# Casting GELU values on ScalarE, evicting results on VectorE, and b1 and beta carried by a constant row

## What was changed

- W1 no longer goes straight from its staging buffer to the scaled fp16 parts. TensorE first multiplies it with w_fold[e], a 128x128 fp32 matrix: diag(gamma) with its row 127 all -gamma[127], and its column 127 all beta (the last normalised value of a token is minus the sum of the others, so its weights are subtracted from theirs, and its place is free for a constant); a second fp32 matmul of one row adds b1 to row 127. ScalarE and VectorE read the product from PSUM.
- The last column of each scattered row is the constant 1 (high part) and 0 (low part), set once by GpSimd; the copies of the row cover 127 columns.
- GELU then needs no bias from a table of columns, and runs on 1024 columns (two PSUM banks) in one instruction. ScalarE also makes the fp16 high part; VectorE makes the low part as before, and does the weighted eviction of the down-projection in one instruction of 512 columns, where ScalarE did it in four of 128.

```diff
-        small_rows = sb("small_rows", [64, 128])
-        cols = sb("cols", [128, 64])
+        small_rows = sb("small_rows", [18, 128])
+        cols = sb("cols", [128, 18])
+        fold = sb("fold", [128, 128])
+        last_row = sb("last_row", [1, 128])
+        b1_row = sb("b1_row", [1, 2, H])
...
-        g_ws = sb("g_ws", [128, E])
+        w_fold = sb("w_fold", [128, E, 128])
...
-                             (small_rows[0:32, :], b1.rearrange("e (c p) -> (e c) p", p=128)),
-                             (small_rows[32:40, :], ln_g), (small_rows[40:48, :], ln_b),
-                             (small_rows[48:50, :], a.rearrange("(r p) o -> r (p o)", r=2)),
+                             (small_rows[0:8, :], ln_g), (small_rows[8:16, :], ln_b),
+                             (small_rows[16:18, :], a.rearrange("(r p) o -> r (p o)", r=2)),
...
-                if n >= 4 and n % 2 == 0:
-                    sp.wait_ge(s_b1_mm, n // 2 - 1)
                 if n % 2 == 0:
                     src, dst = W1[n // 2], w_stage[:, n % 4, :]
+                    sp.dma_start(b1_row[:, n // 2 % 2, :], b1[n // 2:n // 2 + 1, :]).then_inc(s_b1_in[n // 2 % 2], 16)
...
+            pool.memset(last_row[:, 127:128], 1.0).then_inc(s_const, 1)
+            pool.wait_ge(s_const, 16)
+            pool.affine_select(out=fold[:, :], in_=ident[:, :], compare_op=ALU.is_ge, fill=-1.0, base=126,
+                               pattern=[[0, 128]], channel_multiplier=-1).then_inc(s_const, 1)
+            hi, lo = (row_out[:, :, :, n * D // 2:(n + 1) * D // 2].bitcast(F16) for n in range(2))
+            pool.memset(hi[:, :, :, D - 1:D], 1.0)
+            pool.memset(lo[:, :, :, D - 1:D], 0.0).then_inc(s_row_set, 1)
+
+            pool.wait_ge(s_row_set, 1)
...
-                    act.wait_ge(s_cols, 2)
-                    act.wait_ge(s_w_staged, 16 * (2 * e + 1))
-                    act.activation(w1h[:, e * H:(e + 1) * H], w_stage[:, e % 2 * 2, :], ACT.Copy,
-                                   scale=g_ws[:, e:e + 1]).then_inc(s_w_hi, 1)
+                    act.wait_ge(s_w_fold_ps, e + 1)
+                    act.activation(w1h[:, e * H:(e + 1) * H], ps_w, ACT.Copy, scale=WS).then_inc(s_w_hi, 1)
...
-                    e = act.value_load(tabs[0:1, bass.ds(t + NT, 1)], min_val=0, max_val=E - 1)
-                    if since(t, 2):
-                        act.wait_ge(s_hid_lo, 2 * t - 2)
                     for half in range(2):
+                        v = slice(half * HC // 2, (half + 1) * HC // 2)
                         act.wait_ge(s_up_ps, 2 * t + (half + 1))
-                        act.nop(nofuse=True)
-                        for c in range(half * HC // 2, (half + 1) * HC // 2):
-                            last = act.activation(hid(q)[:, c, :], ps_up[:, c, :], ACT.Gelu,
-                                                  bias=b1c[:, bass.ds(e * HC + c, 1)], scale=1.0 / WS)
-                        last.then_inc(s_gelu, 1)
-                t, q = s, k % 2
-                if tile(t):
-                    act.wait_ge(s_down_ps, t + 1)
-                    act.wait_ge(s_sel, 3 * t + 3)
-                    r = k % YB
-                    if since(t, YB):
-                        act.wait_ge(s_y_out[r], (t - r) * (16 * TC // YB))
-                    for c in range(TC):
-                        last = act.activation(yw[:, r, c, :], ps_y(q)[:, c, :], ACT.Copy,
-                                              scale=w_sel[:, k, c:c + 1])
-                    last.then_inc(s_yw, 1)
+                        if since(t, 2):
+                            act.wait_ge(s_hid_lo, 2 * t + (half - 3))
+                        act.activation(hid(q)[:, v, :], ps_up[:, v, :], ACT.Gelu, scale=1.0 / WS).then_inc(s_gelu, 1)
+                        if since(t, 2) and half == 0:
+                            act.wait_ge(s_down_ps, t - 1)
+                        act.wait_ge(s_gelu, 2 * t + (half + 1))
+                        act.copy(hid_h(q)[:, v, :], hid(q)[:, v, :]).then_inc(s_hid_hi, 1)
...
-            dve.tensor_scalar(g_ws[:, :], cols[:, 32:40], WS, None, ALU.mult).then_inc(s_cols, 1)
+            FOLD = [128, E, 128]
+            dve.tensor_tensor(w_fold[:, :, :], spread(fold[:, :], FOLD, 1), spread(cols[:, 0:E], FOLD, 2),
+                              ALU.mult).then_inc(s_fold, 1)
+            dve.wait_ge(s_fold, 1)
+            dve.tensor_copy(w_fold[:, :, 127], cols[:, E:2 * E]).then_inc(s_fold, 1)
...
-                    dve.tensor_copy(hi, xn[:, q1, :, :]).then_inc(s_xn_hi, 1)
+                    dve.tensor_copy(hi[:, :, 0:D - 1], xn[:, q1, :, 0:D - 1]).then_inc(s_xn_hi, 1)
...
-                    dve.tensor_tensor(lo, xn[:, q1, :, :], hi, ALU.subtract).then_inc(s_xn_lo, 1)
+                    dve.tensor_tensor(lo[:, :, 0:D - 1], xn[:, q1, :, 0:D - 1], hi[:, :, 0:D - 1], ALU.subtract).then_inc(s_xn_lo, 1)
...
-                    dve.scalar_tensor_tensor(w1l[:, v], w_stage[:, e % 2 * 2, :], g_ws[:, e:e + 1], w1h[:, v],
-                                             ALU.mult, ALU.subtract).then_inc(s_w_lo, 1)
+                    dve.scalar_tensor_tensor(w1l[:, v], ps_w, WS, w1h[:, v], ALU.mult, ALU.subtract).then_inc(s_w_lo, 1)
...
-                    if e == E - 1:
-                        dve.wait_ge(s_b1_mm, E)
-                        dve.tensor_tensor(b1c[:, :], ps[:, 7, 256:256 + E * HC], cols[:, 0:E * HC], ALU.add).then_inc(s_b1c, 1)
...
-                        dve.wait_ge(s_gelu, 2 * t + (half + 1))
-                        dve.tensor_copy(hid_h(q)[:, v, :], hid(q)[:, v, :]).then_inc(s_hid_hi, 1)
                         dve.wait_ge(s_hid_hi, 2 * t + (half + 1))
                         dve.tensor_tensor(hid_l(q)[:, v, :], hid(q)[:, v, :], hid_h(q)[:, v, :],
                                           ALU.subtract).then_inc(s_hid_lo, 1)
+                t, q, r = s, k % 2, k % YB
+                if tile(t):
+                    dve.wait_ge(s_down_ps, t + 1)
+                    dve.wait_ge(s_sel, 3 * t + 3)
+                    if since(t, YB):
+                        dve.wait_ge(s_y_out[r], (t - r) * (16 * TC // YB))
+                    dve.tensor_tensor(yw[:, r, :, :], ps_y(q), spread(w_sel[:, k, :], [128, TC, D], 2), ALU.mult).then_inc(s_yw, 1)
...
+                    pe.wait_ge(s_b1_in[e % 2], 16 * (e // 2 + 1))
+                    if e == 0:
+                        pe.wait_ge(s_fold, 2)
+                    else:
+                        pe.wait_ge(s_w_lo, 2 * e - 1)
                     if e == E - 1:
                         pe.wait_ge(s_route, ROUTE)
-                    for c in range(HC):
-                        last = pe.matmul(ps[:, 7, 256 + e * HC + c:257 + e * HC + c], w_stage[:, e % 2 * 2, c * 128:(c + 1) * 128],
-                                         cols[:, 40 + e:41 + e], start=True, stop=True)
-                    last.then_inc(s_b1_mm, 1)
+                    pe.matmul(ps_w, w_fold[:, e, :], w_stage[:, e % 2 * 2, :], start=True, stop=False)
+                    pe.matmul(ps_w, last_row[:, :], b1_row[:, e % 2, :], start=False, stop=True).then_inc(s_w_fold_ps, 1)
```

More of the change, by code:

```diff
@@ L67, in program @@
         ps_r = ps[:, 7, 0:BLK * E].rearrange("p (b e) -> p b e", e=E)
+        ps_w = ps[:, 7, :]
         ident = sb("ident", [128, 128])
@@ L102, in program @@
         w2l = sb("w2l", [128, E * H], F16)
-        b1c = sb("b1c", [128, E * HC])
         b2_f = sb("b2_f", [1, E * D])
@@ L166, in program @@
         s_const = sem("s_const")
+        s_row_set = sem("s_row_set")
         s_w_rows = sem("s_w_rows")
@@ L178, in program @@
         s_w_lo = sem("s_w_lo")
-        s_b1_mm = sem("s_b1_mm")
-        s_b1c = sem("s_b1c")
+        s_b1_in = [sem(f"s_b1_in{n}") for n in range(2)]
+        s_w_fold_ps = sem("s_w_fold_ps")
+        s_fold = sem("s_fold")
         s_b2_parts = sem("s_b2_parts")
@@ L448, in _ @@
             for t, v in ((ident, 0.0), (tri_b, 1.0), (ones_b, 1.0), (ones2, 1.0), (ones_row, 1.0),
-                         (seen, 0.0), (zero8, 0.0)):
+                         (seen, 0.0), (zero8, 0.0), (last_row, 0.0)):
                 pool.memset(t[:, :], v).then_inc(s_const, 1)
@@ L457, in _ @@
             pool.iota(iota_i[:, 2 * E:], pattern=[[1, NT]], base=0, channel_multiplier=0).then_inc(s_const, 1)
-            pool.wait_ge(s_const, 14)
+            pool.wait_ge(s_const, 15)
             pool.affine_select(out=ident[:, :], in_=ident[:, :], compare_op=ALU.not_equal, fill=1.0, base=0,
@@ L601, in spread @@
                 return ap.unsqueeze(dim).to_broadcast(shape)
-            dve.wait_ge(s_const, 16)
+            dve.wait_ge(s_const, 19)
             dve.tensor_copy(rev[:, :], iota_i[:, 0:E])
@@ L607, in _ @@
             dve.tensor_copy(tile_no[:, :], iota_i[:, 2 * E:]).then_inc(s_prep, 1)
-            dve.wait_ge(s_w_rows, 16 * 9)
+            dve.wait_ge(s_w_rows, 16 * 8)
             prep = Chain(dve, s_prep, 1, 4)
@@ L623, in _ @@
             dve.wait_ge(s_cols_T, 1)
```

(15 more changed lines are left out.)

## The program it belongs to

```python
B, N, D, E, H = 128, 128, 128, 8, 512
x = x + gnn(layernorm(x), adj, W, a)              # masked attention in each of 128 graphs, elu
xt = x.reshape(B * N, D); z = layernorm(xt)
probs = softmax(z @ Wr + br)                      # 8 experts
top_p, top_idx = top_k(probs, 2); weights = top_p / top_p.sum(-1)
xn = (z - mean(z)) * rsqrt(var(z) + 1e-5)         # a second normalisation
xe = xn * ln_g[e] + ln_b[e]                       # gamma and beta of expert e
h = gelu(xe @ W1[e] + b1[e])                      # 512 hidden columns
y = h @ W2[e] + b2[e]
out = x + (weights * y[the two experts]).sum()
```

## The kernel as it stood

| | before |
|---|---|
| median of 3 runs | 979.17 us |
| profiled execution, its span | 981.2 us, 979.3 us |
| TensorE busy | 700.8 us (72%) |
| VectorE busy | 703.1 us (72%) |
| ScalarE busy | 524.1 us (54%) |
| GpSimd busy | 588.2 us (60%) |
| granted TensorE clock, mean | 0.85 |
| granted clock of the slice 24.5 to 49 us | 0.6 |
| bias products (L953) on the chain of waits | 1.50 us each, at 25.21, 35.71 and 48.28 us |
| loading weights' rows to VectorE's first group, on the chain | b_l L622 ends at 13.03 us, first group starts at 15.45 us |

### Profiler output for the unedited kernel

The page is one execution under the profiler, slowest core; times in us unless marked ns, Lnnn a source line. Parts: engine busy times, 40 slices in busy tenths (PEclk is TensorE's granted clock), DMA queues, the critical chain, the costliest instruction groups (busy, mean ns, idle before and its releaser), DMA issues.

```text
span 979.3 us, 23157 instructions
## 1 busy us (share of the span) xinstructions
PE 700.8 (72%) x6066; PEld 512.2 (52%) x6067; DVE 703.1 (72%) x2408; ACT 524.1 (54%) x1308; POOL 588.2 (60%) x560
## 2 busy tenths in 40 slices
PE   2888777676866675502999999999999999980000
PEld 2666666565755554400666666666666666660000
DVE  4489888887888889751777777777777777762554
ACT  1587676675767666301666666666666666650000
POOL 0003677666576667773577777877777777772000
PEclk9698788787789788555999999999999999995555
DMA  3315521111111111136343434343444343425998
GB/s 106 94 44 146 178 71 49 51 44 47 39 52 46 48 45 51 53 97 127 66 89 81 95 85 90 78 90 82 92 89 90 82 90 82 95 58 161 306 306 256
DMA packets 190431, 94.26 MB, mean 96 GB/s; under 512 B 122981, under 2 KB 181148, under 8 KB 190376
## 3 DMA queue, kind: packets, MB, share of 16 engines
q1 hardware_dynamic: 173096, 59.56, 25.6%
q0 software_dynamic: 17280, 34.13, 10.8%
HBM read 30.11 MB, written 46.74 MB: 78 GB/s over the span
## 4 chain that ended last, share of the span: by engine, by line
issue 30%; POOL 22%; PE 13%; DVE 13%; ACT 10%; DMA 9%; SPq 1%; ACTq 1%; POOLq 1%; DVEq 0%
POOL y_d L482 19%; DMA w1l<-y_d 6%; ACT arena L554 4%; PE ps L1009 4%; PE ps L943 3%; ACT arena L543 3%; POOL rows_d L472 3%; ACT arena L497 2%; PE ps L964 2%; PE ps L966 2%; DMA x<-in_x_dram 1%; DVE x L808 1%; DVE arena L745 1%; DVE x L923 1%; DVE x L925 1%
## 5 line engine op out<-in xcount | busy, mean ns | idle before, releaser
L482 POOL DMA_INDIRECT y_d<-yw,y_idx x284 | 328.7, 1157 | 107.8 <-issue 87.2
L472 POOL DMA_INDIRECT rows_d<-row_out,idx x256 | 257.2, 1005 | 191.7 <-issue 106.6
L580 ACT ACTIVATE arena<-ps,b1c 128x512 f32<-128x512 f32 x284 | 179.9, 684 | 54.4 <-PE ps L1055 48.4
L915 DVE TENSOR_TENSOR arena<-arena 128x1024 f16<-128x1024 f32 x142 | 174.0, 1225 | 4.9
L913 DVE CAST arena<-arena 128x1024 f16<-128x1024 f32 x142 | 106.2, 748 | 97.3 <-ACT arena L580 97.3
L1070 PE MATMUL ps<-w2h,arena 128*128 x2272 | 173.9, 219 | 0.0
L591 ACT ACTIVATE yw<-ps,w_sel 128x128 f32<-128x128 f32 x284 | 81.3, 368 | 131.7 <-PE ps L1070 131.7
L1070 PEld LDWEIGHTS ps<-w2h,arena 128*128 128x128 f16 x2272 | 136.0, 98 | 16.1 <-issue 16.1
L1053 PE MATMUL ps<-rT,w1h 128*128 128x512 f16 x284 | 109.0, 384 | 42.5 <-DMA rT<-rows_d 34.8
L943 PE MATMUL ps<-ident,arena 128*128 128x128 f32 x384 | 75.4, 329 | 62.0 <-ACT arena L554 28.7
L1070 PE MATMUL ps<-w2l,arena 128*128 x1136 | 109.8, 219 | 0.0
(11 more groups left out here) (167 smaller groups left out, 1111.3 us busy)
## 6 DMA issues: line engine op xcount, KB each, us to landing
x<-in_x_dram SPq DMA_DIRECT2D x16, 512.0 KB
w1h<-y_d SPq DMA_DIRECT2D x8, 1024.0 KB, 6.5
w1l<-y_d SPq DMA_DIRECT2D x8, 1024.0 KB, 7.1
out_dram<-x SPq DMA_DIRECT2D x16, 512.0 KB, 4.1
y_d<-yw,y_idx POOLq DMA_INDIRECT x284
w_stage<-in_L_ffn_W_dram SPq DMA_DIRECT2D x16, 256.0 KB, 2.6
rows_d<-row_out,idx POOLq DMA_INDIRECT x256, 2.3
rows_d<-pad SPq DMA_DIRECT2D x9, 264.0 KB, 4.4
```

The costliest lines, as they stand in the source:

```text
L472: pool.indirect_dma_start(rows_d[:, :], bass.IndirectOffsetOnAxis(ap=idx[:, kg, n:n + 1], axis=0), row_out[:, kg, n % GB, :], None).then_i ...
L482: pool.indirect_dma_start(y_d[:, :], bass.IndirectOffsetOnAxis(ap=y_idx[:, k, c:c + 1], axis=0), yw[:, k % YB, c, :], None, bounds_check=P ...
L580: last = act.activation(hid(q)[:, c, :], ps_up[:, c, :], ACT.Gelu, bias=b1c[:, bass.ds(e * HC + c, 1)], scale=1.0 / WS)
L915: dve.tensor_tensor(hid_l(q)[:, v, :], hid(q)[:, v, :], hid_h(q)[:, v, :], ALU.subtract).then_inc(s_hid_lo, 1)
```

## On the chip

The kernel needs nearly the same time, 0.47% more.

The changed kernel takes 984.18 us (median of 12 runs, 982.03 to 987.91) against 979.53 us for the kernel before (12 runs, 976.35 to 983.93). The ratio is 1.0047 with a 95% interval of 1.0027 to 1.0068: 4.6 us slower (2.6 to 6.7). 988 us was forecast.

The account below looks back on a forecast made before the run. The prediction took TensorE to bound the expert stage (305.08 of 310 us busy) and the attention stage's first slots to pay. It summed 5.8 + 2 + 1.2 + 1 = 10 us and forecast 988 us, range 979 to 997 us.

Parts of the forecast that it names:

- building w_fold costs 1.2 us on the chain: Before the attention stage's first group: VectorE builds w_fold, 1024 elements, in about 1.2 us on the chain of waits.
- three experts, with their products on the chain at the lower clock level, pay 1.9 us each, 5.8 us: Attention stage's first slots: two fp32 products of 1.71 us replace 1.50 us of one-column products, mostly at 0.6 clock.
- the later experts add 2 us: Attention stage's later slots: VectorE and ScalarE lead, but ScalarE's w1h now waits for the product; 2 us added.
- the tile period doesn't move; filling and draining cost 1 us: Expert stage: ScalarE's 4.4 us and VectorE stay under TensorE's 5.85 us a tile; GELU and cast taking turns adds 1 us.
- the 127-wide copies cost nothing: Row copies narrowed to 127 columns: counted as nothing, like the dropped bias load and small memsets.
- a clock lifted by the fold's products: Attention stage: TensorE's added work lifts its clock earlier, saving ten us, ending near 975 us; faster by over 0.3%: 0.10.
- The opposite theory, that the expert stage pays: Expert stage, theory 2 of the experiments: GELU and cast sharing one engine cost; exchange alone 3 to 5 us slower.

## Review

### Why the prediction was right in direction and too large

The forecast was 988 us, slower by 9; measured was 984.18 against 979.53 us, slower by 4.6.

**The main cause** is the fold of gamma, beta and b1 into W1 at the start of the kernel. With the fold taken out and the rest of the change kept the kernel took 970.0 us, 14.1 us less than with it; with the fold's two products done twice it took 1007.4 us, 23 us more. What the fold replaced, TensorE's one-column products, was worth 4.4 us (974.8 us without them, against 979.2). By the traces a net loss of about 7 us at the start meets a gain of about 2 us in the expert stage. The medians don't add up as neatly: 14.1 less 4.4 leaves 9.7 us for the start. Each of these medians is known to 2 or 3 us, and the 2.7 us beyond the traces' 7 are not placed.

**How the 7 us is made up.** Up to the first up-projection the two traces with the old start have 458.1 and 454.5 us, the two with the fold 460.9 and 465.9 us; the means are 7.1 us apart. The traces of all seven kernels, in stretches (us):

| kernel | to VectorE's first update of x1 | first to fifth | fifth to the first up-projection |
|---|---|---|---|
| before | 48.25 | 43.03 | 366.79 |
| only the expert stage's engines exchanged (old start) | 48.38 | 40.42 | 365.68 |
| changed | 50.98 | 43.52 | 366.35 |
| changed, engines as before (fold kept) | 53.72 | 43.52 | 368.69 |
| changed, without the fold | 43.14 | 40.46 | 364.55 |
| changed, the fold's products twice | 65.38 | 51.94 | 366.56 |
| before, without the one-column products | 40.72 | 40.40 | 370.46 |

Between old start and fold the means differ by 4.0, 1.8 and 1.3 us. The last stretch holds none of the fold's products, and over the seven traces it varies by 5.9 us, so the 1.3 us may be chance. With the 2.0 us of the expert stage (427.5 against 429.5 us) that makes 5.1 us, beside the 4.6 us measured. The two profiled executions alone would have said 0.8 us (980.1 against 979.3 us): the one of before happened to stay long at the lower clock level, its fp32 product of 512 columns still taking 1.71 us at 50 us, where the changed one's took 0.86 us at 43 us. With two traces on each side the 7 us are themselves an estimate. The stage behind the last scatter, the same code everywhere, took 90.5 to 94.2 us, another spread that one pair of traces can't see through.

**Step: "building w_fold costs 1.2 us on the chain".** Right: the copies behind it started at 16.49 us instead of 15.23, 1.3 us later.

**Step: "three experts, with their products on the chain at the lower clock level, pay 1.9 us each, 5.8 us".** This is the term that was mis-sized. At the lower level a pair costs even more than said, 3.7 to 4.1 us in place of 1.50 us of one-column products. But up to VectorE's first update of x1 the means are only 4.0 us apart, of which 1.3 is w_fold. So the first three experts paid 2.7 us together. The very first pair, 4.1 us long at 16.8 us, moved TensorE's next long step by about 1.0 us, as VectorE and ScalarE were preparing the first group meanwhile; and the third pair of the changed kernel met the rise of the clock and took 2.4 us. The last of the three products that the prediction charged, at 48.28 us, lies behind that update: in its slot the fold's two traces took 9.2 us and the old start's 11.3, still at the lower level, and 8.6 us. The prediction read the clock from one execution. In the kernel before TensorE leads only until it reaches its upper level, and of its 512-column products of the attention itself three ran at the lower level in the trace that the prediction had, one or two in the other three traces; at the upper level the pair takes 1.91 us.

**Step: "the later experts add 2 us".** A little low by the trace of the old start that was at the upper level throughout: with the fold the first to the fifth group took 43.52 us in both traces, there 40.42 us, 3.1 us for four experts, 0.8 each. (The other took 43.03 us, its first slot at the lower level.) A slot there is led by VectorE at 9.1 to 9.2 us; the pair lengthens TensorE's part past it and makes 9.85.

**Step: "the tile period doesn't move; filling and draining cost 1 us".** The instructions had the sizes forecast: the eviction took 684 ns (0.7 forecast) and a GELU or cast of 1024 columns 1.02 to 1.05 us (1.1 forecast). TensorE is still busy 305.9 of 310 us. From the first up-projection to the first down-projection it took 8.75 us instead of 9.45, and from the last down-projection to the last scatter 12.6 instead of 11.3: 0.6 us more in sum, near the forecast. But the 71 tiles between took 406.1 us instead of 408.7. That the stage gained 2 us where 1 us of loss was forecast is the second miss, of the same size as the first. What the prediction left out is GpSimd, which is as full as TensorE: its 284 scatters follow each other 0.30 us apart from the first to the last, so they set where the stage ends. They took 328.7 us before and 327.1 us after, and from the first to the last 414.9 and 413.1 us; that is 1.7 of the 2.0 us. TensorE reached its last down-projection 3.3 us sooner, but the last tile's scatters then started 4.9 us after its result was ready, where it had been 3.1. TensorE's own 2.6 us lie between the first matmul of a down-projection and the next up-projection: 2.69, 2.69, 2.75 and 3.13 us in the mean in the four slots of the loop, where it was 2.72, 2.69, 2.80 and 3.21. No wait for another engine is recorded there. Why these gaps and the scatters became shorter stays open.

**Step: "the 127-wide copies cost nothing".** Right: the copy of the high part took 420 ns at 4 x 127 columns, 418 at 4 x 128. The Trainium skill (VectorE: DVE Perf Modes, section "Mode 2×_2P — use both read ports for one tensor") asks an even count of the outermost dimension (or an odd one that is equal in source and destination), which stays 4 here, not of the row; the trace agrees, the length is the same.

**The rival, a clock lifted by the fold's products,** isn't borne out. The clock rose before 43 us in the changed kernel, but between 38 and 45 us too in a kernel with the old start, and in a kernel with the fold it hadn't at 44 us. The extremes point the other way: with the products twice it hadn't risen at 56 us, and in the kernels that had neither these products nor the one-column ones, or only lacked the latter, it had by 42 and by 33 us.

**The opposite theory, that the expert stage pays,** falls with the kernel without the fold, 9.6 us faster than before with the changed expert stage in it. With the exchange of engines alone the kernel took 981.4 us, 1.8 us over before (interval 0.4 to 4.2 us), with 432.2 us for its expert stage in its one trace, 2.7 over before: its scatters took 331.2 us where they had taken 328.7. So the exchange alone does cost something. With the GELU on 1024 columns beside it the stage took 427.5 us; why the two together do better than either was not tried.

### What to carry to other kernels

Work added to an engine that doesn't lead a stage costs only what exceeds its spare time, and the next like piece costs all of its length: 0.7 us for the first pair of products, 2.1 us for the second. Ahead of TensorE's rise to its upper clock level a pair took 3.7 to 4.1 us instead of 1.91, so preparation of weights with fp32 products is dearest at the start, unless other engines are busy with something that TensorE must wait for anyway: the first pair of 4.1 us cost 1.0 us there. The same code differs between executions by as much as a change of half a per cent: compare stage by stage over several traces before an offset is read from one pair. And where two engines are full, price both: here GpSimd's scatters, not TensorE, set the end of the stage.

### What the runs showed of the hardware that was not expected

- The moment at which TensorE leaves the lower level differs by over one slot for the same code: with the old start the 512-column fp32 product took 1.71 us at 50 us in one execution and the transposes were fast at 45 us in another; the first up-projection then started at 458.1 and at 454.5 us. Nor is the rise final: in the kernel before the two passes of the product took 1.06 us each again at 88 us, where the profile grants 0.50, after 0.59 us at 77 us.
- The profile's granted clock reads 1.00 from 25 to 35 us in the kernel with the engines exchanged, while the same product took 1.71 us there, its length at the lower level; the clock's first record in that trace lies at 42.7 us. Ahead of the first record the lengths of equal instructions are the better clock.
- An fp32 product of 128 rows and 512 columns took 0.86 us at the upper level and a K = 1 product of the same columns (b1's row) 1.05 us: a single row of input saves nothing. The Trainium skill (FP8 and Floating Point Precision, section "TensorE Precision Notes") counts four passes for true fp32. As an estimate from that, 4 x 512 columns at 2.4 GHz are 0.85 us, and the trace agrees with its 0.86 us.
- The engine that the chain of waits names in a balanced stage is no proof. Before, the chain ran through GpSimd's scatters (22% of the span, TensorE 13%), after through TensorE, though TensorE was 98% busy in both, and GpSimd's scatters followed each other without a pause in both. From the page of the kernel after:

```profile
PE 46%; issue 13%; DVE 12%; ACT 11%; POOL 7%; DMA 7%; ACTq 1%; SPq 1%; DVEq 0%; POOLq 0%
```
